# A graph layer that gathers its source rows in chunks of 127 edges in place of 128

**Profile.** One profiled execution on the slowest core, in us unless ns is written; L12 is line 12 of the kernel. 1 busy time (PEld: TensorE's weight loads), 2 busy tenths in 40 slices (PEclk: granted clock), 3 DMA queues, 4 the chain that ended last, 5 costly groups with the idle time before them and its releaser, 6 DMA issues.

```text
span 538.8 us, 12106 instructions
## 1 busy us (share of the span) xinstructions
PE 450.7 (84%) x3338; PEld 411.7 (76%) x3338; DVE 310.5 (58%) x1009; ACT 100.3 (19%) x210; POOL 380.9 (71%) x410
## 2 busy tenths in 40 slices
PE   2888988988988988988988988988988888999681
PEld 1888977877887877877877887877777777889670
DVE  7566655565555555565565565465465565465484
ACT  6022022022022022022012112111111111100353
POOL 6777777777777777777777777777777777775301
PEclk9999999998989999999998988999999998999997
DMA  8494333333333333333333333333333333333024
GB/s 244 119 298 148 107 100 104 107 106 102 104 107 103 103 106 107 104 102 105 107 104 103 105 107 104 102 106 107 102 103 106 107 103 103 107 108 89 5 70 169
DMA packets 29524, 60.53 MB, mean 112 GB/s; under 512 B 7532, under 2 KB 17000, under 8 KB 29512
## 3 DMA queue, kind: packets, MB, share of 16 engines
q0 software_dynamic: 18768, 51.27, 32.7%
q1 hardware_dynamic: 10330, 8.90, 5.2%
q10 hardware_dynamic: 414, 0.20, 0.1%
HBM read 57.15 MB, written 3.20 MB: 112 GB/s over the span
## 4 chain that ended last, share of the span: by engine, by line
POOL 38%; PE 25%; issue 22%; DVE 7%; DVEq 3%; ACT 1%; DMA 1%; POOLq 0%; ACTq 0%
POOL rows L282 38%; PE sums L744 13%; PE proj L713 11%; DVEq L557 2%; DVE ring L535 1%; DVE ln_stats L647 1%; ACT z L437 1%; DVE ring L546 1%; DMA rows<-in_x,staged 1%; DVE ring L548 1%; DVE select L529 1%; DVE z L642 1%; DVEq L546 0%; PE proj L815 0%; PE proj L732 0%
## 5 line engine op out<-in xcount | busy, mean ns | idle before, releaser
L282 POOL DMA_INDIRECT rows<-in_x,staged x391 | 371.8, 951 | 121.4 <-issue 115.5
L744 PE MATMUL sums<-select,rows 128*128 128x128 f32 x1564 | 267.9, 296 | 62.7 <-DVE select L529 31.6
L744 PEld LDWEIGHTS sums<-select,rows 128*128 128x128 f32 x1564 | 213.6, 198 | 98.0 <-issue 49.5
L535 DVE TENSOR_TENSOR ring<-ring,sums 128x256 f32 x391 | 165.1, 422 | 159.2 <-PE sums L744 155.2
L713 PE MATMUL proj<-ring,w_sb 128*128 (+1 forms) x1664 | 250.5, 282 | 0.7 <-DVE ring L548 0.7
L713 PEld LDWEIGHTS proj<-ring,w_sb 128*128 128x128 f32 x1664 | 221.9, 198 | 0.9 <-DVE ring L548 0.9
L529 DVE TENSOR_SCALAR select<-lattice,key 128x128 f32<-128x128 f32 x391 | 119.9, 307 | 9.2 <-DVE ring L548 5.8
L346 ACT ACTIVATE staged<-source 128x4 int32 (+1 forms) x97 | 19.7, 205 | 345.1 <-PE sums L744 345.0
L393 ACT ACTIVATE ring<-zeros 128x2048 f32 x23 | 43.9, 1910 | 0.0
L546 DVE TENSOR_TENSOR ring<-ring (+1 forms) x24 | 10.3, 427 | 39.4 <-issue 39.4
L349 ACT ACTIVATE agg_t<-proj 128x128 f32 (+1 forms) x52 | 14.4, 277 | 68.6 <-PE proj L713 68.6
(11 more groups left out here) (78 smaller groups left out, 71.2 us busy)
## 6 DMA issues: line engine op xcount, KB each, us to landing
rows<-in_x,staged POOLq DMA_INDIRECT x391, 2.7
z<-in_x SPq DMA_DIRECT2D x1, 3072.0 KB
w_sb<-in_L_gnn_weight SPq DMA_DIRECT2D x1, 2048.0 KB
out<-z SPq DMA_DIRECT2D x3, 640.0 KB
out<-z SPq DMA_DIRECT2D x1, 512.0 KB
out<-z SPq DMA_DIRECT2D x1, 384.0 KB
out<-z SPq DMA_DIRECT2D x1, 256.0 KB
src_rows<-in_src ACTq DMA_DIRECT2D x1, 192.0 KB
```

The source lines that it names most:

```text
L282: pool.indirect_dma_start(out=rows[:, slot, :], out_offset=None, in_=x[:, :], in_offset=bass.IndirectOffsetOnAxis(ap=indices, axis=0)).the ...
L535: dve.tensor_tensor(ring[:, :, :, bass.ds(at, WINDOW)], ring[:, :, :, bass.ds(at, WINDOW)], sums[:, k % SUM_SLOTS, 0:DIM].rearrange("p (h ...
L744: last = pe.matmul(sums[:, k % SUM_SLOTS, h * P:(h + 1) * P], rows[:, k, h * P:(h + 1) * P], select[:, k % SEL_SLOTS, :, :].rearrange("p r ...
```

**Timings so far.**

| | before |
|---|---|
| median of 3 runs (lowest, highest) | 539.93 us (538.55, 540.23) |
| span of the profiled execution | 538.8 us |
| TensorE matmul busy | 450.7 us (84%) |
| TensorE weight load busy | 411.7 us (76%) |
| GpSimd busy | 380.9 us (71%) |
| VectorE busy | 310.5 us (58%) |
| ScalarE busy | 100.3 us (19%) |
| moved by DMA | 60.53 MB, mean 112 GB/s |

**Reference program.**

```python
all_h = jnp.einsum('ni,rio->nro', x, weight)          # 8 relations, 256 x 256 each
msg = all_h[src, rel]
agg = jax.ops.segment_sum(msg, dst, num_segments=3125)
mean = jnp.mean(agg, axis=0)
var = jnp.mean(jnp.square(agg - mean), axis=0)
h = (agg - mean) * jax.lax.rsqrt(var + 1e-5) * gamma + beta
out = layernorm(x + h, axis=-1)
```

**Patch.** A chunk is 127 edges: every table row, index column, gather, `select` and chunk matmul covers 127 in place of 128. 50,000 edges make 394 chunks (the last of 89 edges) in place of 391 (the last of 80). The 23 phases of 16 chunks stay; the rest behind them has 26 chunks in place of 23, and the chunk of the rest from which the next tile may be projected moves from 10 to 13. The order of the work on every engine stays. The diff, cut to its core:

```diff
+ROWS = 127
-CHUNKS = -(-EDGES // P)
-LAST_EDGES = EDGES - (CHUNKS - 1) * P
+CHUNKS = -(-EDGES // ROWS)
+LAST_EDGES = EDGES - (CHUNKS - 1) * ROWS
...
-LAST_AT = 10
+LAST_AT = 13
...
-        src_rows = sb("src_rows", [P, BLOCKS, P], I32)
+        src_rows = sb("src_rows", [P, BLOCKS, ROWS], I32)
...
-        block_edges = FULL_BLOCKS * P * P
+        block_edges = FULL_BLOCKS * P * ROWS
...
-                sp.dma_start(staged[:, 0, :], src[0:PART * P].rearrange("(k e) -> e k", e=P)).then_inc(first_staged, 16)
+                sp.dma_start(staged[0:ROWS, 0, :], src[0:PART * ROWS].rearrange("(k e) -> e k", e=ROWS)).then_inc(first_staged, 16)
...
             def gather(slot, indices, done):
                 pool.indirect_dma_start(
-                    out=rows[:, slot, :], out_offset=None, in_=x[:, :],
+                    out=rows[0:ROWS, slot, :], out_offset=None, in_=x[:, :],
                     in_offset=bass.IndirectOffsetOnAxis(ap=indices, axis=0)).then_inc(done, 16)
 
             def gather_part(h, n):
                 for k in range(n):
-                    gather(h * PART + k, staged[:, h, k:k + 1], gathered[h * PART + k])
+                    gather(h * PART + k, staged[0:ROWS, h, k:k + 1], gathered[h * PART + k])
...
             def stage(h, column):
-                act.activation(staged[:, h, :], source[:, bass.ds(column, PART)], ACT.Copy).then_inc(stage_loaded[h], 1)
+                act.activation(staged[0:ROWS, h, :], source[0:ROWS, bass.ds(column, PART)], ACT.Copy).then_inc(stage_loaded[h], 1)
...
-                    dve.tensor_scalar(select[:, k % SEL_SLOTS, :, :], lattice[:, :, :], key[:, bass.ds(c, 1)],
+                    dve.tensor_scalar(select[0:ROWS, k % SEL_SLOTS, :, :], lattice[0:ROWS, :, :], key[0:ROWS, bass.ds(c, 1)],
                                       None, ALU.is_equal).then_inc(selected, 1)
...
-                return pe.transpose(to[:, q * P:q * P + n], table[0:n, q, :], ident[0:n, 0:n])
+                return pe.transpose(to[0:ROWS, q * P:q * P + n], table[0:n, q, :], ident[0:n, 0:n])
...
                     for h in range(HALVES):
-                        last = pe.matmul(sums[:, k % SUM_SLOTS, h * P:(h + 1) * P], rows[:, k, h * P:(h + 1) * P],
-                                         select[:, k % SEL_SLOTS, :, :].rearrange("p r n -> p (r n)"),
+                        last = pe.matmul(sums[:, k % SUM_SLOTS, h * P:(h + 1) * P], rows[0:ROWS, k, h * P:(h + 1) * P],
+                                         select[0:ROWS, k % SEL_SLOTS, :, :].rearrange("p r n -> p (r n)"),
                                          start=True, stop=True)
```

More of the change, by code:

```diff
@@ L82, in sem @@
             return ctx.enter_context(nc.semaphore(name))
-        src_rows = sb("src_rows", [P, BLOCKS, P], I32)
-        dst_rows = sb("dst_rows", [P, BLOCKS, P], I32)
-        rel_rows = sb("rel_rows", [P, BLOCKS, P], I32)
-        src_f = sb("src_f", [P, BLOCKS, P])
+        src_rows = sb("src_rows", [P, BLOCKS, ROWS], I32)
+        dst_rows = sb("dst_rows", [P, BLOCKS, ROWS], I32)
+        rel_rows = sb("rel_rows", [P, BLOCKS, ROWS], I32)
+        src_f = sb("src_f", [P, BLOCKS, ROWS])
         base = sb("base", [P, BLOCKS])
-        offset = sb("offset", [P, BLOCKS, P])
-        key_rows = sb("key_rows", [P, BLOCKS, P])
+        offset = sb("offset", [P, BLOCKS, ROWS])
+        key_rows = sb("key_rows", [P, BLOCKS, ROWS])
         extremes = sb("extremes", [P, 2, BLOCKS])
@@ L190, in rest_block @@
         def rest_block(v):
-            return v[block_edges:block_edges + last_full * P].rearrange("(c e) -> c e", e=P)
+            return v[block_edges:block_edges + last_full * ROWS].rearrange("(c e) -> c e", e=ROWS)
         def last_chunk(v):
@@ L246, in _ @@
             load_rest(sp, dst_rows, dst, dst_in)
-            sp.dma_start(dst_rows[last_full:REST_CHUNKS, FULL_BLOCKS, LAST_EDGES:P],
-                         dst[EDGES - (P - LAST_EDGES):EDGES].rearrange("(a b) -> a b", a=1)).then_inc(dst_in, 16)
+            sp.dma_start(dst_rows[last_full:REST_CHUNKS, FULL_BLOCKS, LAST_EDGES:ROWS],
+                         dst[EDGES - (ROWS - LAST_EDGES):EDGES].rearrange("(a b) -> a b", a=1)).then_inc(dst_in, 16)
             load_rest(sp, rel_rows, rel, rel_in)
@@ L314, in _ @@
                         pool.sem_inc(part_started, 1)
-                        gather(0, staged[:, 0, 0:1], g_gathered[g])
+                        gather(0, staged[0:ROWS, 0, 0:1], g_gathered[g])
             for h in range(HALVES):
@@ L341, in _ @@
             act.wait_ge(src_turned, 1)
-            act.activation(source[:, 0:CHUNKS], turned[:, 0, 0:CHUNKS], ACT.Copy).then_inc(source_ready, 1)
+            act.activation(source[0:ROWS, 0:CHUNKS], turned[0:ROWS, 0, 0:CHUNKS], ACT.Copy).then_inc(source_ready, 1)
             act.wait_ge(source_ready, 2)
             def stage(h, column):
-                act.activation(staged[:, h, :], source[:, bass.ds(column, PART)], ACT.Copy).then_inc(stage_loaded[h], 1)
+                act.activation(staged[0:ROWS, h, :], source[0:ROWS, bass.ds(column, PART)], ACT.Copy).then_inc(stage_loaded[h], 1)
             def copy_agg(o, column, count, done):
@@ L409, in _ @@
                 act.wait_ge(g_turned, 1)
-                act.activation(key[:, 0:CHUNKS], turned[:, 1, 0:CHUNKS], ACT.Copy).then_inc(g_key, 1)
+                act.activation(key[0:ROWS, 0:CHUNKS], turned[0:ROWS, 1, 0:CHUNKS], ACT.Copy).then_inc(g_key, 1)
                 with act.Fori(0, TILES) as t:
@@ L413, in _ @@
                         act.wait_ge(g_multiplied, t * CHUNKS + c + 1)
-                        act.activation(staged[:, 0, 0:1], source[:, bass.ds(c, 1)],
+                        act.activation(staged[0:ROWS, 0, 0:1], source[0:ROWS, bass.ds(c, 1)],
                                        ACT.Copy).then_inc(g_staged, 1)
@@ L480, in _ @@
             then(dve.tensor_tensor(offset[:, :, :], dst_rows[:, :, :],
-                                   base[:, :, None].to_broadcast([P, BLOCKS, P]), ALU.subtract))
+                                   base[:, :, None].to_broadcast([P, BLOCKS, ROWS]), ALU.subtract))
             dve.wait_ge(rel_in, 48)
@@ L491, in _ @@
             dve.wait_ge(keys_turned, 1)
-            then(dve.tensor_copy(key[:, 0:CHUNKS], turned[:, 1, 0:CHUNKS]))
+            then(dve.tensor_copy(key[0:ROWS, 0:CHUNKS], turned[0:ROWS, 1, 0:CHUNKS]))
             dve.memset(ring[:, 0, :, 2 * P:3 * P], 0.0).then_inc(ring_cleared, 1)
@@ L616, in _ @@
                         dve.wait_ge(g_multiplied, t * CHUNKS + c + 1)
-                        dve.tensor_scalar(select_tile[:, :, :], lattice_tile[:, :, :], key[:, bass.ds(c, 1)],
+                        dve.tensor_scalar(select_tile[0:ROWS, :, :], lattice_tile[0:ROWS, :, :], key[0:ROWS, bass.ds(c, 1)],
                                           None, ALU.is_equal).then_inc(g_selected, 1)
                     dve.wait_ge(g_selected, (t + 1) * CHUNKS)
-                    dve.tensor_scalar(key[:, 0:CHUNKS], key[:, 0:CHUNKS], float(-P), None,
+                    dve.tensor_scalar(key[0:ROWS, 0:CHUNKS], key[0:ROWS, 0:CHUNKS], float(-P), None,
                                       ALU.add).then_inc(g_shift, 1)
@@ L792, in _ @@
                                 h, part = b // 2, b % 2
-                                last = pe.matmul(sums[:, b, :], rows[:, 0, h * P:(h + 1) * P],
-                                                 select_tile[:, part * 4:part * 4 + 4, :].rearrange("p r n -> p (r n)"),
+                                last = pe.matmul(sums[:, b, :], rows[0:ROWS, 0, h * P:(h + 1) * P],
+                                                 select_tile[0:ROWS, part * 4:part * 4 + 4, :].rearrange("p r n -> p (r n)"),
                                                  start=False, stop=False)
```

**Estimate beforehand.** GpSimd's making of gather descriptors was taken to bound the kernel: 539.9 + 3.8 (three more gathers) + 15 (late first index load) + 4 (landing of the last gather) = about 563 us, range 525 to 605 us.

**Outcome.** New time over old: 2.189, so slower.

| | before | after |
|---|---|---|
| median (lowest, highest) | 539.97 us (538.55, 540.23) | 1181.32 us (1180.71, 1182.11) |
| ratio, 95% interval | | 2.189 [2.186, 2.192] |
| span of the profiled execution | 538.8 us | 1179.5 us |

The kernel takes 2.19 times as long. The forecast was 563 us with a range to 605. First the page of the changed kernel, cut to the totals, the chain of waits and the costliest groups.

The account below looks back on a forecast made before the run.

Parts of the forecast that it names:

- longer landing: Gathers by one DMA engine: landing 7.2 us in place of 2.7, hidden by sixteen slots except behind the last gather, 4 us.
- GpSimd's gathers bound the kernel: GpSimd's making of gather descriptors sets the time, from 4.3 to 494.0 us, at 1.256 us a gather.
- Three more gathers add 3.8 us: On GpSimd: three more gathers at the old 1.256 us each add 3.8 us, all on the path.
- 127 rows go to one engine: DMA transfers: 127 is prime, so nothing splits it evenly over 16 engines; if one engine takes all, two costs follow.
- late first index load: First index load, 508 values of 4 bytes on one engine: holds up the first gather, hence everything, taken as 15 us.
- a dearer descriptor loop: On GpSimd, outside the sum: a higher price for each gather would add 39 us for each 0.1 us.
- The rival it took for stronger: One-engine gathers cost GpSimd less, below 1.155 us; TensorE sets the pace, 527 us; chance of faster 0.25.

**Why the prediction was wrong.**

**The main cause.** A gather of 127 rows costs GpSimd 2548 ns in place of 949, because its rows go to one DMA engine and all 16 queues then get 127 descriptors where an even deal of 128 rows gives them 8. With the gather alone put back to 128 rows, chunks still of 127 edges, the kernel took 545.4 us and a gather 948 ns. With other counts the price followed the descriptors of one queue:

```
rows gathered   engines with data   descriptors a queue   GpSimd, median ns   packets
128             16                    8                    949                 48
126             14                    9                    997                 64
122              2                   61                   1668                272
127              1                  127                   2548                528
```

From 61 to 127 this is (2548 - 1668) / 66 = 13.3 ns a descriptor, from 9 to 61 12.9 ns. With rows of 256 bytes in place of 1 KB a gather of 127 still took 2548 ns. That GpSimd writes fillers for the idle engines is read from packet sizes (15 x 127 x 4 bytes a gather); what the fillers hold was not looked at. In all four counts each idle engine has as many fillers as a busy one has rows. So the runs do not tell whether GpSimd pays for the fillers or for the length of one queue.

**The sum, redone.** The last gather starts at 1128.4 us in place of 494.0: 390 intervals dearer by 2.854 - 1.256 us are 623 us, three more intervals 9 us, the later first gather 2 us. Behind it the run takes 51.1 us in place of 44.8, mostly by the longer landing of the last gather. Together 641 us.

**"GpSimd's gathers bound the kernel": right, and more so after.** The gathers had 38% of the chain before and have 81% after. Before the change it was nearly a tie: with the gathers back at 128 rows, and still one every 1.253 us without a wait for a slot, the chain that ended last went 56% over TensorE and 11% over GpSimd.

**"Three more gathers add 3.8 us": right as a term.** With the gathers back at 128 rows the kernel lost 5.5 us: 394 gathers at the old price, and a first gather that started at 6.1 us in place of 4.3.

**"127 rows go to one engine": right.** The Trainium skill's page "DMA: Bandwidth & Descriptors", section "Why a DMA increments its semaphore by 16 and not by 1", says that the number of engines is the largest up to 16 that divides the slowest dimension of both access patterns, here the rows, and gives 1 for 127. The packets of all four row counts here agree, with 16, 14, 2 and 1 engines; the section's exception for some software-made copies did not apply to these gathers. It also says that on GpSimd's path all 16 engines post to the semaphore; the packets agree, with 16 of 4 bytes in every gather beside those of rows and fillers.

**The step that failed: what that does to GpSimd.** The prediction drew two consequences from the one engine, a late first index load and a longer landing, and kept 1.256 us for a gather, which then measured 2.854. It named "a dearer descriptor loop" at 39 us for each 0.1 us as an aside outside the sum, and its range ended 0.11 us a gather above the sum. Yet the loop bounds the kernel, and the count of rows is what feeds it. The rival it took for stronger, that a gather for one engine costs GpSimd less, went the other way. No row of before had a gather of another count, so its price could not be read; that was a reason for a much wider range upward, not for keeping the old price. The question left out was how many descriptors the 16 queues get, rather than how many carry data: by the packets 16 x 127 = 2032 against 128.

**The late first index load: mis-sized.** Taken as 15 us from a mean of 43 ns a packet, it was 2.3 us: the first gather starts at 6.60 us in place of 4.31. That mean was made of packets mostly of 1 KB; packets of 4 bytes take about 9 ns in the trace, so 476 of them in a row about 4.3 us. The timeline shows the load and what stands around it:

```profile
0.74 0.34 SPq L243 DMA_DIRECT2D staged<-in_src  x1
...
1.15 4.23 SPq L198 DMA_DIRECT2D dst_rows<-in_dst  x1
...
6.60 2.75 POOL L283 DMA_INDIRECT rows<-in_x,staged  x1 [4.79 <-DMA staged<-in_src]
```

The issue of the next load on the same queue takes 4.23 us, where it took 0.49 before. It sets no part of the end beyond the 2.3 us.

**The longer landing: right in mechanism, too small.** A gather lands after 10.4 us in place of 2.7, where 7.2 was forecast, and behind the last one the kernel lost 6.3 us where 4 was forecast. The forecast counted the one engine's packets and nothing before or behind them. One engine's 32 data packets take 31 x 203 + 139 ns = 6.4 us. The rest, by estimate, is GpSimd's own 2.55 us and about 1.3 us that the kernel before has too (2.7 less 0.95 less two packets of 220 ns). Only the last one shows in the time, as the chain of waits has it (start us, us, what):

```profile
1125.50 2.55 POOL rows L283
1128.05 0.30 issue
1128.36 10.30 DMA rows<-in_x,staged
1138.66 0.04 issue
```

**What to carry to other kernels.**

Where GpSimd makes the descriptors, choose a row count for an indirect DMA that deals evenly over the 16 engines, and pad with an unused index rather than drop a row: one row more took this kernel from 1181 to 545 us. Of the multiples of 16 only 128 was run; 126 rows, on 14 engines, cost 48 ns a gather more. Before costing a change of a shape that a DMA generator sees, ask how the count divides over the engines and what the generator writes for the engines that get nothing. When the changed quantity is an input of the very instruction that bounds the kernel, its old duration is not a measurement of the new one, and the range must say so.

**What the runs showed of the hardware.**

- One row fewer can make a gather 2.7 times as dear on GpSimd (949 to 2548 ns); a quarter of the bytes makes it no cheaper (2548 ns).
- Most of VectorE's select builds (fp32, 128 elements a partition) last until GpSimd has made the gather that they run beside: their median went from 281 to 1556 ns. It depends on when a select starts. Of the 337 that start 0.5 to 2 us into a gather of 2.55 us, 311 end within 0.1 us behind its end; the 48 that start in its first 0.5 us take 0.28 us as before. In the timeline:

```profile
800.28 2.55 POOL L283 DMA_INDIRECT rows<-in_x,staged  x1 [0.31 <-issue]
...
801.17 1.70 DVE L530 TENSOR_SCALAR select<-lattice,key 127x128 f32<-127x128 f32 x1
...
805.99 2.55 POOL L283 DMA_INDIRECT rows<-in_x,staged  x1 [0.30 <-issue]
...
806.83 1.75 DVE L530 TENSOR_SCALAR select<-lattice,key 127x128 f32<-127x128 f32 x1
```

  The gathers end at 802.83 and 808.54 us, the selects at 802.87 and 808.58. The ring adds (tensor by tensor) show it seldom: their median stays at 422 ns, the mean goes from 422 to 486. The Trainium skill's page "DMA: Bandwidth & Descriptors", section "SWDGE vs HWDGE vs iDMA", says that GpSimd writes its descriptor rings in the same SBUF that VectorE locks it out of in its 2-port mode; here it is VectorE that is seen waiting. No run here tells whether that lock is the reason. It cost next to no time: with rows of 256 bytes the gathers took as long, the selects started later in them and took 558 ns on average in place of 1371, and the kernel took 1178.7 us in place of 1181.3.
- TensorE's granted clock was 0.55 to 0.61 of full speed, most of the time at its 1.2 GHz level, while it waited for gathers between the chunks (359.1 us in all), and 0.96 when the gathers were back at 128 rows, as in the kernel before (0.96 over the span, with some of the page's 40 slices at 0.8). That too was an effect: a matmul of the chunk took 434 ns in place of 296, and TensorE has 1% of the chain that ended last.
